# First feed-forward of a two-layer tower: the shared expert's blocks moved in among the routed tiles

**Profiler page.** One profiled execution on the slowest core, in us unless ns is written; L12 is line 12 of the kernel. 1 busy time (PEld: TensorE's weight loads), 2 busy tenths in 40 slices (PEclk: granted clock), 3 DMA queues, 4 the chain that ended last, 5 costly groups with the idle time before them and its releaser, 6 DMA issues. The chain is left out here.

```text
span 1521.3 us, 26215 instructions
## 1 busy us (share of the span) xinstructions
PE 1344.6 (88%) x9088; PEld 1169.7 (77%) x9088; DVE 919.2 (60%) x1927; ACT 648.5 (43%) x1213; POOL 519.7 (34%) x444
## 2 busy tenths in 40 slices
PE   6899999999677886289999963999999999999996
PEld 4589999998675776077887842888888888888885
DVE  3647888788786443757777765444444544444542
ACT  2335444444242444113444541444545544444542
POOL 6300000000033576130000013555666665566653
PEclk9799999999867899589999985999999999999998
DMA  2200000000141232500000042444455554444432
GB/s 59 91 8 15 8 15 8 0 1 1 57 139 35 65 100 88 160 8 8 1 1 2 2 156 83 92 104 97 97 104 121 108 115 105 97 98 102 101 58 28
DMA packets 51734, 96.40 MB, mean 63 GB/s; under 512 B 9081, under 2 KB 36226, under 8 KB 49346
## 3 DMA queue, kind: packets, MB, share of 16 engines
q0 software_dynamic: 29600, 45.91, 15.5%
q1 hardware_dynamic: 22050, 49.38, 10.1%
HBM read 67.08 MB, written 28.18 MB: 63 GB/s over the span
## 5 line engine op out<-in xcount | busy, mean ns | idle before, releaser
L1936 POOL DMA_INDIRECT out<-f_y,f_slot_i x128 | 211.6, 1653 | 196.5 <-ACT f_y L2038 168.5
L1927 POOL DMA_INDIRECT f_rows<-xn_rows,f_slot_i x128 | 137.2, 1071 | 53.6 <-issue 35.0
L2077 DVE TENSOR_TENSOR f_hid<-f_p_value,f_silu 128x512 f32<-128x512 f32 x128 | 88.3, 690 | 105.4 <-PE f_p_value L71 105.4
L71 PE MATMUL f_p_y<-f_w_hi,f_hid_hi 128*128 128x256 f32 x512 | 149.4, 292 | 0.0
L2029 ACT CAST f_hid_hi<-f_hid 128x512 fp32r<-128x512 f32 x128 | 79.4, 621 | 154.1 <-DVE f_hid L2077 154.1
L71 PE MATMUL f_p_y<-f_w_lo,f_hid_hi 128*128 128x256 f32 x512 | 143.3, 280 | 0.0
L71 PE MATMUL f_p_y<-f_w_hi,f_hid_lo 128*128 128x256 f32 x512 | 143.2, 280 | 0.0
L2082 DVE TENSOR_TENSOR f_hid_lo<-f_hid,f_hid_hi 128x512 fp32r<-128x512 f32 x128 | 88.9, 694 | 69.3 <-ACT f_hid_hi L2029 66.5
L854 POOL MEMSET f_combine<- 128x16 f32 x1 | 0.1, 126 | 329.8 <-POOLq L119 329.8
L71 PEld LDWEIGHTS f_p_y<-f_w_hi,f_hid_hi 128*128 128x128 f32 x512 | 96.2, 188 | 4.3 <-ACT f_y L2038 1.4
L71 PEld LDWEIGHTS f_p_y<-f_w_hi,f_hid_lo 128*128 128x128 f32 x512 | 97.5, 190 | 0.0
(11 more groups left out here) (384 smaller groups left out, 4051.2 us busy)
## 6 DMA issues: line engine op xcount, KB each, us to landing
f_w<-in_f_w SPq DMA_DIRECT2D x16, 1024.0 KB, 5.4
f_w<-in_f_w SPq DMA_DIRECT2D x16, 512.0 KB, 5.4
f_w_raw<-in_f_w SPq DMA_DIRECT2D x9, 512.0 KB, 3.8
a_w_raw<-in_a_w SPq DMA_DIRECT2D x8, 256.0 KB, 2.5
xn_rows<-f0a_ln_xn SPq DMA_DIRECT2D x4, 512.0 KB, 5.7
f_x_hi<-y_rows SPq DMA_DIRECT2D x4, 512.0 KB, 7.3
f_x_lo<-y_rows SPq DMA_DIRECT2D x4, 512.0 KB, 7.9
out<-all_h SPq DMA_DIRECT2D x1, 2048.0 KB, 12.3
```

Source lines behind the costliest of these rows:

```text
L71: mm = pe.matmul(out, lhs, rhs, start=first and n == 0, stop=last and n == len(pairs) - 1)
L1927: pool.indirect_dma_start(out=rows[cc][:, q, :], out_offset=None, in_=rows_d, in_offset=slots(e, HALF * cc + q)).then_inc(rows_in[cc], 16)
L1936: pool.indirect_dma_start(out=out_rows, out_offset=slots(e, b), in_=y[cc][:, q, :], in_offset=None, compute_op=ALU.add).then_inc(added[b], 16)
L2077: dve.tensor_tensor(hid[f % 2][:], p_value[f % 2][:], silu[f % 2][:], ALU.mult)\
```

**Starting point.**

- time, median of 3 (lowest, highest): 1523.12 us (1522.22, 1527.53)
- profiled execution, its span: 1523.18 us, 1521.3 us
- TensorE busy: 1344.6 us, 88%
- VectorE busy: 919.2 us, 60%
- ScalarE busy: 648.5 us, 43%
- GpSimd busy: 519.7 us, 34%
- granted TensorE clock, mean: 0.936 of full

**Task.**

```python
h = _L0_tok_ref(x, ...)
h = h + _L0_attn_ref(_layernorm(h), ...)
h = h + _L0_ffn_ref(_layernorm(h), ...)      # the part that changes
h = h + _L1_attn_ref(_layernorm(h), ...)
...
def _L0_ffn_ref(x, gate_w, gate_b, sw1, sb1, sw2, sb2, w1, b1, w2, b2):
    t = x.reshape(-1, Dm)
    shared = _gelu(t @ sw1 + sb1) @ sw2 + sb2
    probs = jax.nn.softmax(t @ gate_w + gate_b, axis=-1)
    topk_p, topk_i = jax.lax.top_k(probs, K)
    combine = jnp.zeros((T, E), t.dtype).at[jnp.arange(T)[:, None], topk_i].set(topk_p)
    h = _gelu(jnp.einsum('td,edf->etf', t, w1) + b1[:, None, :])
    y = jnp.einsum('etf,efd->etd', h, w2) + b2[:, None, :]
    routed = jnp.einsum('te,etd->td', combine, y)
    return (routed + shared).reshape(Bb, Ss, Dm)
```

**Change tried.** The shared expert keeps only its first block and the first half (the hidden layer) of its second ahead of the loop; the other ten units (`filler`) follow tiles 3, 6, 9 and so on. The routed output bias is added to each tile by VectorE from rows spread over the partitions, which replaces ScalarE's copy; the shared one enters as two more products with a row of ones. The low parts of the weights from the fourth on are cut by VectorE, of the last ones inside the loop. Each step of the loop has one bank in place of two, and the second turn comes ahead of the first product. The rows come back in eight pieces in place of four.

```diff
+    POOL_CUTS, RAW = 3, 3
+    BACK = S // 2
+    units = [(name, cc, i) for cc in range(1, CH) for name in ("hidden", "output") for i in range(2)][2:]
+    filler = {3 + 3 * n: unit for n, unit in enumerate(units)}
...
-        p_x, p_h = p_hid[0], p_hid[1]
-        p_t = [p_gate, p_tab]
+        p_x, p_h = sp.ps("p_x", [P, BANK]), sp.ps("p_h", [P, BANK])
+        p_t, p_y = sp.ps("p_t", [P, BANK]), sp.ps("p_y", [P, BANK])
+        p_gate, p_tab = p_t, p_y
...
+        def pipeline(steps, between):
+            for i in range(NT + 3):
+                for lag, step in steps:
+                    if 0 <= i - lag < NT:
+                        step(i - lag)
+                between(i)
+        def lo_made(engine, e):
+            engine.wait_ge(w_lo_ok, min(e + 1, POOL_CUTS))
+            wait(engine, w_lo_late, e + 1 - POOL_CUTS)
...
             def load(e):
-                wait(sync, w_lo_ok, e - 1)
-                sync.dma_start(w_raw[e % 2][:], w_d[e]).then_inc(w_in[e % 2], 16)
+                if e >= RAW:
+                    lo_made(sync, e - RAW)
+                sync.dma_start(w_raw[e % RAW][:], w_d[e]).then_inc(w_in[e % RAW], 16)
...
-            for e in range(NE):
+            for e in range(POOL_CUTS):
                 pool.wait_ge(w_hi_ok, e + 1)
...
-            for cc in range(2):
-                for m in range(K):
-                    hidden(cc, m)
+            for m in range(K):
+                hidden(0, m)
             count_places()
-            for cc in range(4):
-                output(cc)
-                if cc < 2:
-                    for m in range(K):
-                        hidden(cc + 2, m)
+            for b in range(2):
+                output(0, b)
+            for m in range(K):
+                hidden(1, m)
             make_table()
-            turn_combine()
-            weigh_b2()
...
-            pipeline((turn, expand, turn_hidden, reduce))
+            pipeline(((0, turn), (2, turn_hidden), (1, expand), (3, reduce)), shared)
...
+            def between(i):                                  # ScalarE
+                if 0 <= i < NE - 6:
+                    cut(6 + i)
+                if filler.get(i, ("",))[0] == "hidden":
+                    gelu(*filler[i][1:])
+            pipeline(((0, cut_rows), (2, cut_hidden), (1, gelu_rows)), between)
...
-            add_y(0)
-            cut_hid(1)
-            cut_hid(2)
             lanes(0)
+            lanes(1)
...
-            add_y(1)
-            cut_hid(3)
-            lanes(1)
-            add_y(2)
             lanes(2)
             lanes(3)
+            for m in range(K):
+                cut_hid(1, m)
...
+            def add_b2(t):
+                dve.wait_ge(made2, t + 1)
+                wait(dve, given[t % DEEP], used(DEEP, t) - 16)
+                dve.tensor_tensor(y[t % DEEP][:], p_y[:, 0:F], b2_rows[:, bass.ds(expert[t], 1), :].squeeze(1), ALU.add)\
+                    .then_inc(y_ok, 1)
+            def between(i):                                  # VectorE
+                if i < NE - 5:
+                    cut_w(5 + i)
+                if filler.get(i, ("",))[0] == "hidden":
+                    cut_hid(*filler[i][1:])
+                if filler.get(i - 1, ("",))[0] == "output":
+                    add_shared(*filler[i - 1][1:])
+            pipeline(((0, cut_rows), (2, cut_hidden), (1, add_b1), (3, add_b2)), between)
```

More of the change, by code:

```diff
@@ L724, in build_ffn0 @@
         b1_rows = sp.sb("b1_rows", [P, NE, F])
-        b2 = sp.sb("b2", [NE, F])
+        b2_rows = sp.sb("b2_rows", [P, NE, F])
+        b2 = sp.sb("b2", [1, F])
+        b2_hi, b2_lo = sp.sb("b2_hi", [1, F], F32R), sp.sb("b2_lo", [1, F], F32R)
+        one_row = sp.sb("one_row", [1, P], F32R)
         tri_f, tri = sp.sb("tri_f", [P, P]), sp.sb("tri", [P, P], BF16)
@@ L748, in build_ffn0 @@
         expert_i = sp.sb("expert_i", [P, TABLE], I32)
-        tile_v = sp.sb("tile_v", [P, J, TABLE], F32R)
         size, second, empty = sp.sb("size", [P, TABLE]), sp.sb("second", [P, TABLE]), sp.sb("empty", [P, TABLE])
         take_i, give_i = sp.sb("take_i", [P, TABLE], I32), sp.sb("give_i", [P, TABLE], I32)
[L752 to L755, removed]
+        w_raw = [sp.sb(f"w_raw{i}", [P, 2, K, F]) for i in range(RAW)]
         w_hi, w_lo = sp.sb("w_hi", [P, 2, K, NE, F], F32R), sp.sb("w_lo", [P, 2, K, NE, F], F32R)
-        p_hid = [[sp.ps(f"p_hid{i}{m}", [P, BANK]) for m in range(K)] for i in range(2)]
-        p_y = [sp.ps(f"p_y{i}", [P, BANK]) for i in range(2)]
-        p_gate, p_tab = sp.ps("p_gate", [P, BANK]), sp.ps("p_tab", [P, BANK])
+        hid = sp.sb("hid", [P, K, BANK])
+        hid_hi, hid_lo = sp.sb("hid_hi", [P, K, BANK], F32R), sp.sb("hid_lo", [P, K, BANK], F32R)
+        p_hid = [sp.ps(f"p_hid{m}", [P, BANK]) for m in range(K)]
+        p_out = [sp.ps(f"p_out{b}", [P, BANK]) for b in range(2)]
+        p_x, p_h = sp.ps("p_x", [P, BANK]), sp.ps("p_h", [P, BANK])
+        p_t, p_y = sp.ps("p_t", [P, BANK]), sp.ps("p_y", [P, BANK])
+        p_gate, p_tab = p_t, p_y
         stats.open(sp)
@@ L762, in build_ffn0 @@
             el = Space(nc, early, "f0a")
[L763 to L766, removed]
+            norm = Norm(sp, c, h, stats.mv, x_hi, x_lo, False, p_out + [p_h, p_x], whole=True, room=el)
+        with ExitStack() as middle:
+            md = Space(nc, middle, "f0m")
+            lane = md.sb("lane", [P, J, P], F32R)
+            tile_v = md.sb("tile_v", [P, J, TABLE], F32R)
         late = ctx.enter_context(ExitStack())
         lt = Space(nc, late, "f0b")
-        lane = lt.sb("lane", [P, J, P], F32R)
         rows = [lt.sb(f"rows{i}", [P, F]) for i in range(AHEAD)]
@@ L776, in build_ffn0 @@
         y = [lt.sb(f"y{i}", [P, F]) for i in range(DEEP)]
-        p_x, p_h = p_hid[0], p_hid[1]
-        p_t = [p_gate, p_tab]
         back = [x_hi, x_lo]
-        w_in = [sp.sem(f"w_in{i}") for i in range(2)]
-        gate_in, small_in, one_ok = sp.sem("gate_in"), sp.sem("small_in"), sp.sem("one_ok")
+        w_in = [sp.sem(f"w_in{i}") for i in range(RAW)]
+        gate_in, small_in = sp.sem("gate_in"), sp.sem("small_in")
         const_ok, tri_ok = sp.sem("const_ok"), sp.sem("tri_ok")
@@ L789, in build_ffn0 @@
         take_ok, give_ok, expert_ok = sp.sem("take_ok"), sp.sem("give_ok"), sp.sem("expert_ok")
-        combine_ok = sp.sem("combine_ok")
-        combine_turned, combine_copied = sp.sem("combine_turned"), sp.sem("combine_copied")
-        w_hi_ok, w_lo_ok = sp.sem("w_hi_ok"), sp.sem("w_lo_ok")
+        weight_ok = sp.sem("weight_ok")
+        b2_hi_ok, b2_lo_ok = sp.sem("b2_hi_ok"), sp.sem("b2_lo_ok")
+        w_hi_ok, w_lo_ok, w_lo_late = sp.sem("w_hi_ok"), sp.sem("w_lo_ok"), sp.sem("w_lo_late")
         hid_made, hid_ok = sp.sem("hid_made"), sp.sem("hid_ok")
         hid_hi_ok, hid_lo_ok = sp.sem("hid_hi_ok"), sp.sem("hid_lo_ok")
-        b2_made, b2_added = sp.sem("b2_made"), sp.sem("b2_added")
         y_made, y_added = sp.sem("y_made"), sp.sem("y_added")
@@ L803, in build_ffn0 @@
         given = [sp.sem(f"given{i}") for i in range(DEEP)]
-        back_in = [sp.sem(f"back_in{i}") for i in range(CH)]
+        back_in = [sp.sem(f"back_in{i}") for i in range(BACK)]
         back_added = sp.sem("back_added")
         block = ctx.enter_context(nc.Block())
[L808 to L813, removed]
+        def pipeline(steps, between):
[7 more added lines that the diff above has]
+            wait(engine, w_lo_late, e + 1 - POOL_CUTS)
         def used(buffers, t):
@@ L833, in _ @@
             for dst, src in ((gate_b[:], gate_b_d[0:1].partition_broadcast(P)), (b1[:], b1_d[:, 0, :]),
-                             (b2[:], b2_d), (b1_rows[:, 1:NE, :], b1r_d.partition_broadcast(P))):
+                             (b2[:], b2_d[0:1]), (b1_rows[:, 1:NE, :], b1r_d.partition_broadcast(P)),
+                             (b2_rows[:, 1:NE, :], b2_d[1:NE].partition_broadcast(P))):
                 sync.dma_start(dst, src).then_inc(small_in, 16)
@@ L838, in _ @@
             store(1)
-            load(3)
             store(2)
             store(3)
-            for e in range(4, NE):
+            for e in range(3, NE):
                 load(e)
@@ L845, in _ @@
                 sync.wait_ge(given[i], 16 * len(range(i, NT, DEEP)))
-            for i in range(CH):
+            for i in range(BACK):
                 for k in range(PICKS):
-                    src = y_rows[k * T + i * BANK:k * T + (i + 1) * BANK, :].rearrange("(s b) f -> b s f", b=P)
-                    dst = back[k][:].bitcast(F32).rearrange("p k (s f) -> p (k s) f", f=F)[:, 4 * i:4 * i + 4, :]
+                    src = y_rows[k * T + 2 * i * P:k * T + 2 * (i + 1) * P, :].rearrange("(s b) f -> b s f", b=P)
+                    dst = back[k][:].bitcast(F32).rearrange("p k (s f) -> p (k s) f", f=F)[:, 2 * i:2 * i + 2, :]
                     sync.dma_start(dst, src).then_inc(back_in[i], 16)
@@ L853, in _ @@
         def _(pool):
-            pool.memset(combine[:, :, 0:1], 1.0).then_inc(one_ok, 1)
```

(164 more changed lines are left out.)

2 lines of the change are left out of this document (1 added, 1 removed).

**Estimate beforehand.** GpSimd was taken to pace the tile loop, with a serial stretch ahead setting its start. 36 us earlier less 13 us on the loop: about 23 us off 1523.1 us, predicted 1500 us, range 1489 to 1511 us.

**Effect.** The edit saved 1.3% of the run time.

The changed kernel takes 1505.17 us (1503.73 to 1505.91, four runs) against 1523.32 us before in the same session: a ratio of 0.9871, 95% interval 0.9856 to 0.9886, 18 us off. Its profiled execution has a span of 1504.2 us, before 1521.3 us.

A forecast was written before the change was run, and what follows sets the result against it.

The forecast's parts named there:

- The tile loop starts some 36 us earlier: First feed-forward: the first tile can follow some 4 us behind the table, at about 462 us instead of 498.51 us.
- The table of places comes 21 us earlier: Serial stretch ahead of the loop: table ready near 458 us, before 479.48, without VectorE's shared-expert share and lane masks.
- The routed bias product and what led to it: Between table and first tile: bias product through TensorE, 11.31 us from 487.27 us, and transposes of combine weights vanish.
- GpSimd sets the loop's pace: Tile loop: a gather and a scatter for each of 39 tiles, 2.56 us a tile; TensorE needs 2.08 us.
- ten blocks of the shared expert cost TensorE some 20 us: Tile loop: 144 products of tile width enter, an estimated 20 us of TensorE.
- its slack of 0.48 us a tile hides much of that: Tile loop: GpSimd's slack of 0.48 us a tile hides much of the added TensorE work at best.
- The loop gives back 12 to 14 us: Tile loop: 12 to 14 us longer through shared-expert blocks, waits for the activation function, and late-loaded weight cuts.
- Single banks let TensorE wait for the activation function: Tile loop: single banks and the new order make TensorE wait, part of the 12 to 14 us; no separate size.
- The strongest way to slower: Tile loop: TensorE waits for every reader, 3.5 us an iteration, kernel about 1526 us; chance of slower 0.03.
- The return in eight pieces: Return of rows after the tile loop: eight pieces change about 1 us.

**Why the prediction was right in direction and too large by 5 us.**

- **The tile loop starts some 36 us earlier.** Right: the first tile turns at 461.19 us in place of 498.51, 37.3 us earlier. This is the main cause of the 18 us gained: the loop gave back 20.0, and the last scatter came 17.4 us earlier.
- **The table of places comes 21 us earlier, without the shared expert's part on VectorE and without masks that run beside GpSimd's weight cuts.** Right: 457.42 in place of 479.48 us, 22.1 us. An instruction of VectorE that works in SBUF beside a cut of GpSimd is held until the cut ends: six of them lost 11.85 us that way before. Only 6.4 us of this stood among the masks that the prediction named, 5.4 us in the choice of places ahead of them, which it did not name, so that the 21 us came out so near is in part luck. With two of the cuts given back to GpSimd, two instructions of 0.69 and 0.17 us took 2.85 and 2.15, and the kernel 1509.2 us. The Trainium skill, page SBUF — State Buffer, section "SBUF: two separate sides", says that VectorE and GpSimd share one pair of ports under an exclusive lock, held for a whole instruction by the one that starts first, where VectorE's instruction has two SBUF inputs against a GpSimd instruction that reads SBUF, or runs in a mode that uses both ports. By that rule an instruction of this kind behind a cut waits for the cut's end, and the traces agree: a scan with two SBUF inputs took 2.00 us beside a cut and 0.69 without, and a cast beside a cut that ended at 450.17 us ended at 450.20. No run here shows in which mode the cast ran.
- **The routed bias product and what led to it held up the first tile, 11 us and more.** Right: 15.3 us by the two traces. Taken alone out of the kernel before, its removal brought 1508.8 us from 1524.6, nearly as much as the whole change. The rest, 22.1 us saved up to the table against 20.0 us given back by the loop, adds little to it.
- **GpSimd sets the loop's pace; ten blocks of the shared expert cost TensorE some 20 us in it, and its slack of 0.48 us a tile hides much of that.** Right as to pace and price: with the blocks left out the loop ran at 2.57 us a tile, 97.6 us, and the blocks take 6 x 2.57 + 4 x 1.40 = 21.0 us. Some 6 to 7 us of these are the shared bias: a product with one row of ones costs about 0.25 us among full ones of 0.12, and without the four in each output block the block took 1.44 us in place of 2.57, the loop was 6.0 us shorter and the kernel took 1496.7 us. The Trainium skill, page TensorE: Matmul & The Clock Gate, section "Why this matters for your kernels", says that a single product over 32 rows takes as long as one over 128; here, for one row and among full products, starts lay 0.21 us apart in place of 0.12, so the measurement decides.
- **The loop gives back 12 to 14 us.** This is the step that failed: it gave back 20.0. The slack hid only 5.8 of the 21.0 us, as the loop was 15.2 us longer with the blocks than without. By slack alone, 1.44 us for three tiles, the six output blocks would add 6 x (2.57 - 1.44) = 6.8 us and the four hidden ones nothing. But three tiles with a hidden block took as long as with an output block (two scatters behind such blocks came at 497.79 and 507.15 us, 9.36 us apart, where GpSimd's pace gives 7.7), because TensorE waits there for ScalarE: without the shared bias an output block took TensorE as long as a hidden one, 1.44 and 1.40 us, and yet three tiles took 8.1 to 8.4 us with the one and 9.1 to 9.7 with the other. And 4.3 us lie ahead of the blocks: from the first turn to the first scatter it took 13.3 us in place of 9.0, and 13.1 with the blocks left out. There VectorE and ScalarE cut the last weights between the steps, 1.21 and 1.03 us each time. Their loads had waited for VectorE's cuts behind the table and ran together with the first gathers, 147 GB/s in all from 459 to 475 us, and the second turn waited 2.45 us for its rows. TensorE's granted clock was 0.52 of full in that stretch, that is almost throughout at 1.2 GHz, the lower of its two levels. What each of these cost was not taken apart. The split itself moves: in the execution of the kernel with a second bank, at the same total time, the first tile turned 40.3 us earlier than before the change and the loop gave back 23.7.
- **Single banks let TensorE wait for the activation function.** The wait is there, the one bank of the turned rows is not its cause: a second bank for the turned rows gave 1505.3 us, and moved 0.84 us of waiting from one turn to the next. ScalarE does the block's two Gelus, 1.27 us, ahead of the tile's work. From 478 to 575 us TensorE waited 3.6 us for the activation and 3.2 us for the turned rows' low parts, and for neither with the blocks left out.
- **The strongest way to slower, 3.5 us an iteration by single banks.** It did not come: with nothing laid between, one bank a step keeps GpSimd's pace.
- **The return in eight pieces changes about 1 us.** It brought 2.4 us up to the first row added and lost 0.6 behind it, 1.8 us in all. The later stages, whose program is the same, then lost 2.1 us; why is open.

Laying the blocks among the tiles was itself needed: with them in a row ahead of the first tile the kernel took 1531.0 us, slower than before.

**What to carry to other kernels.**

Look first for what a serial stretch ahead of a loop is made of, and move out of it what the loop can hide; but price each moved block against the slack of the few iterations that it falls into, on every engine that it uses, and not against the sum of the slack. A bias brought in by a product with one row is not cheap on a TensorE that sets the pace. Work given to GpSimd is not free for VectorE while both work in SBUF.

**What was not expected of the hardware.**

The granted clock of TensorE is not the same in two executions at the same instructions. Up to the table the changed kernel and the one with the second bank run the same instructions. Stretches with their granted clock, first of the changed kernel, then of the other (length, busy time by engine, clock, share of DMA, GB/s):

```profile
448.00:452.00 4.00, 4.00 (x11) 3.03 (x11) 3.93 (x10) 1.27 (x2) 0.00 (x0) 0.50 0.00 0
472.00:476.00 4.00, 4.00 (x23) 3.59 (x22) 2.34 (x5) 0.42 (x1) 1.50 (x1) 0.72 0.00 0
476.00:480.00 4.00, 3.74 (x29) 3.14 (x28) 2.56 (x7) 1.70 (x5) 2.00 (x3) 1.00 0.21 70
```

```profile
448.00:452.00 4.00, 4.00 (x25) 3.50 (x23) 4.00 (x8) 2.72 (x5) 0.00 (x0) 0.87 0.02 4
472.00:476.00 4.00, 4.00 (x15) 3.33 (x16) 0.35 (x1) 0.37 (x1) 2.22 (x2) 0.50 0.21 66
476.00:480.00 4.00, 4.00 (x22) 4.00 (x21) 2.58 (x7) 1.53 (x4) 0.60 (x1) 0.53 0.02 4
```

A share of 0.50 is 1.2 GHz, the lower of its two levels, and 1.00 is 2.4 GHz. From 440 to 448 us TensorE was busy throughout at the lower level in both; why it rose sooner in the second is open. With the clock up near 450 us the table was ready 2.9 us earlier (454.50 against 457.42 us), but then TensorE stood at the lower level for most of 472 to 480 us, where the other had risen to the upper one by 476, and the last scatter came at 588.18 against 587.34 us. With the blocks left out of the loop, too, the table came at 455.21 us, though nothing had changed ahead of it. A difference of 3 us inside such a stretch is therefore no evidence by itself.

GpSimd's own issue seems to wait for VectorE as well: a scatter of 0.98 us took 1.74 at 474.50 us, beside a weight cut of VectorE from 474.14 to 475.36. The same first scatter took 1.73 us with the blocks left out of the loop, and 1.01 us in the kernel before, where VectorE cut no weights. No run parts the cut from the place in the loop.
